# Source terms replicated first in ScalarE's round; loops turned every twelve groups; steering numbers loaded for three groups at a time

### Which function is being tuned?

```python
h = (x @ W).reshape(n, HEADS, C)                       # HEADS = 4, C = 64
a_src = einsum('nhc,hc->nh', h, att_src); a_dst = einsum('nhc,hc->nh', h, att_dst)
logits = a_src[src] + a_dst[dst]                       # 50000 edges and one own edge for each node
logits = where(logits >= 0, logits, 0.2 * logits)
ex = exp(logits - seg_max[dst])
out = segment_sum((ex / denom[dst])[:, :, None] * h[src], dst)
x = x + relu(out.reshape(n, 256) + bias)
```

### What does the change do?

On ScalarE `replicate` moves from behind `weigh` to the head of the step. All three looping engines turn their loop every 12 groups instead of every 6 (3 turns and 8 groups unrolled behind them, where it was 7 turns and 2 groups). VectorE and TensorE load their steering numbers for three groups in one load, in every third group; VectorE's number of blocks and its "redo" number become one number, so its load brings 2 per group, TensorE's 1.

```diff
+ROUND = 12
-            plan = sb(st, "plan", [1, NG * 4], I32)
+            plan = sb(st, "plan", [1, NG * 2], I32)
+            plan_pe = sb(st, "plan_pe", [1, NG], I32)
...
                 for m in range(first, SLOTS3):
-                    step(m, m % SLOTS6, m // SLOTS6)
-                ring(eng, SLOTS3, NG - 2, step, SLOTS6)
+                    step(m, m % ROUND, m // ROUND)
+                ring(eng, SLOTS3, NG - 2, step, ROUND)
...
                 def step(m, c, i):                       # ScalarE
+                    x, s, r = at(m, c, i, 2, SLOTS6)
+                    if there(x):
+                        replicate(x, s, r, at(m, c, i, 2, 2)[1])
                     x, s, r = at(m, c, i, 2, SLOTS3)
                     if there(x):
                         distances(x, s, r, at(m, c, i, 2, 2)[1])
...
                         weigh(g, s, at(m, c, i, -1, SLOTS6)[1])
-                    x, s, r = at(m, c, i, 2, SLOTS6)
-                    if there(x):
-                        replicate(x, s, r, at(m, c, i, 2, 2)[1])
...
-                def turn_maxima(x, s6):                  # TensorE
-                    pe.load([spans[s6], redo], plan[0:1, bass.ds(x * 4 + 1, 2)])
-                    many = pe.snap(redo, min_val=1, max_val=2)
+                def turn_maxima(x, r):
+                    if r % 3 == 0:
+                        n = min(3, NG - x) if isinstance(x, int) else 3
+                        pe.load(odds[r % SLOTS6:r % SLOTS6 + n], plan_pe[0:1, bass.ds(x, n)])
+                    many = odd(r)
...
-                done(dve.tensor_copy(pl[:, :, 1], ra[:, :, 2]), wait=False)
-                done(dve.tensor_scalar(pl[:, :, 2], down[:], 1.0, None, ALU.add))
+                done(dve.tensor_scalar(plan_pe[:], ra[:, :, 2], 2.0, None, ALU.is_ge))
+                done(dve.tensor_tensor(plan_pe[:], plan_pe[:], down[:], ALU.max))
+                done(dve.tensor_scalar(plan_pe[:], plan_pe[:], 1.0, None, ALU.add))
+                done(dve.tensor_copy(pl[:, :, 1], plan_pe[:]))
...
-                def seek(x, s, s2, s6):                  # VectorE
-                    dve.load([lows[s6], spans[s6], redos[s6]], plan[0:1, bass.ds(x * 4, 3)])
-                    many = redo_of(s6)
+                def seek(x, s, s2, r):
+                    if r % 3 == 0:
+                        n = min(3, NG - x) if isinstance(x, int) else 3
+                        dve.load([h for k in range(n) for h in (lows[r + k], odds[(r + k) % SLOTS6])],
+                                 plan[0:1, bass.ds(x * 2, n * 2)])
+                    many = odd(r)
```

More of the change, by code:

```diff
@@ L1349, in at @@
             def at(m, c, i, shift, slots):
-                return m + shift, (c + shift) % slots, i * (SLOTS6 // slots) + (c + shift) // slots
+                return m + shift, (c + shift) % slots, i * (ROUND // slots) + (c + shift) // slots
             def there(g):
@@ L1471, in _ @@
                 turned = pe.alloc_register("pe_turned")
-                spans = [pe.alloc_register(f"pe_spans{k}") for k in range(SLOTS6)]
-                redo = pe.alloc_register("pe_redo")
+                odds = [pe.alloc_register(f"pe_odd{k}") for k in range(SLOTS6)]
                 for r in (gave, extra, turned):
@@ L1486, in spread, with odd @@
                     mm.then_inc(s_z, 1)
-                def turn_maxima(x, s6):
-                    pe.load([spans[s6], redo], plan[0:1, bass.ds(x * 4 + 1, 2)])
-                    many = pe.snap(redo, min_val=1, max_val=2)
+                def odd(r):
+                    return pe.snap(odds[r % SLOTS6], min_val=1, max_val=2)
+                def turn_maxima(x, r):
[3 more added lines that the diff above has]
+                    many = odd(r)
                     pe.wait_ge(s_u, x + 1)
@@ L1499, in turn_maxima, with give_am @@
                             pe.reg_add(turned, turned, 1)
-                def give_am(g, s, s2, s6):
-                    many = pe.snap(spans[s6], min_val=1, max_val=NT)
+                def give_am(g, s, s2, r):
+                    many = odd(r)
                     pe.wait_ge(s_amw, g + 1)
@@ L1518, in give_am, with sum_group @@
                             pe.reg_add(gave, gave, 1)
-                def sum_group(g, s, s6):
-                    many = pe.snap(spans[s6], min_val=1, max_val=NT)
+                def sum_group(g, s, s6, r):
+                    many = odd(r)
                     pe.wait_ge(s_exg, g + 1)
@@ L1537, in step @@
                     if there(g):
-                        sum_group(g, s, at(m, c, i, -2, SLOTS6)[1])
+                        sum_group(g, s, at(m, c, i, -2, SLOTS6)[1], (c - 2) % ROUND)
                     g, s, r = at(m, c, i, -1, SLOTS3)
                     if there(g):
-                        give_am(g, s, at(m, c, i, -1, 2)[1], at(m, c, i, -1, SLOTS6)[1])
+                        give_am(g, s, at(m, c, i, -1, 2)[1], (c - 1) % ROUND)
                     if there(m + 1):
-                        turn_maxima(m + 1, at(m, c, i, 1, SLOTS6)[1])
+                        turn_maxima(m + 1, (c + 1) % ROUND)
                     if there(m + 2):
@@ L1574, in _ @@
                 done(dve.tensor_tensor(down[:], down[:], of_sub[0:1, :, 6], ALU.max))
-                pl, ra = (t[:].rearrange("p (g f) -> p g f", f=4) for t in (plan, ranges))
+                pl, ra = (t[:].rearrange("p (g f) -> p g f", f=f) for t, f in ((plan, 2), (ranges, 4)))
                 done(dve.tensor_copy(pl[:, :, 0], ra[:, :, 0]), wait=False)
-                done(dve.tensor_copy(pl[:, :, 1], ra[:, :, 2]), wait=False)
-                done(dve.tensor_scalar(pl[:, :, 2], down[:], 1.0, None, ALU.add))
+                done(dve.tensor_scalar(plan_pe[:], ra[:, :, 2], 2.0, None, ALU.is_ge))
+                done(dve.tensor_tensor(plan_pe[:], plan_pe[:], down[:], ALU.max))
+                done(dve.tensor_scalar(plan_pe[:], plan_pe[:], 1.0, None, ALU.add))
+                done(dve.tensor_copy(pl[:, :, 1], plan_pe[:]))
                 done(dve.tensor_single_scalar(lim[:, :, 0], first, 5, ALU.arith_shift_right))
@@ L1605, in _, with low_of, odd @@
                 shrunk = dve.alloc_register("dve_shrunk")
[L1606 to L1616, removed]
+                lows = [dve.alloc_register(f"dve_low{k}") for k in range(ROUND)]
+                odds = [dve.alloc_register(f"dve_odd{k}") for k in range(SLOTS6)]
+                def low_of(r):
+                    return dve.snap(lows[r], min_val=0, max_val=NT - 1)
+                def odd(r):
+                    return dve.snap(odds[r % SLOTS6], min_val=1, max_val=2)
                 for r in (gave, extra, sought, turned, redone, shrunk):
@@ L1658, in turn_beyond @@
                         dve.reg_add(turned, turned, 1)
-                def seek(x, s, s2, s6):
-                    dve.load([lows[s6], spans[s6], redos[s6]], plan[0:1, bass.ds(x * 4, 3)])
-                    many = redo_of(s6)
+                def seek(x, s, s2, r):
[3 more added lines that the diff above has]
+                                 plan[0:1, bass.ds(x * 2, n * 2)])
+                    many = odd(r)
                     dve.wait_ge(s_off, x + 1)
@@ L1679, in seek @@
                     with dve.If(many > 1):
-                        lo = low_of(s6)
+                        lo = low_of(r)
                         w = dve.snap(redone)
@@ L1705, in merge @@
                 def merge(m, c, i):
-                    many = redo_of(c)
+                    many = odd(c)
                     lo = low_of(c)
@@ L1710, in merge @@
                         flying = [(m + d, (c + d) % SLOTS3) for d in (-3, -2) if there(m + d)]
-                        los = [low_of((c + d) % SLOTS6) for d in (-3, -2) if there(m + d)]
+                        los = [low_of((c + d) % ROUND) for d in (-3, -2) if there(m + d)]
                         w = dve.snap(shrunk)
@@ L1741, in merge, with window_am @@
                         raise_top(AM, AH, lo, m, half).then_inc(s_mg, 1)
-                def window_am(g, s, s6):
-                    many = spans_of(s6)
-                    lo = low_of(s6)
+                def window_am(g, s, r):
+                    many = odd(r)
+                    lo = low_of(r)
                     ws = Done(dve, s_as, g * 6)
@@ L1789, in logits, with weigh @@
                     dve.tensor_tensor(lgv, lrv[:, :, 0:HEADS], lrv[:, :, HEADS:AH], ALU.subtract).then_inc(s_lg, 1)
-                def weigh(g, s, s6):
-                    many = spans_of(s6)
+                def weigh(g, s, s6, r):
+                    many = odd(r)
                     dve.wait_ge(s_ex, g + 1)
@@ L1810, in weigh, with add @@
                             dve.reg_add(extra, extra, 1)
-                def add(g, s, s6):
-                    lo = low_of(s6)
+                def add(g, s, r):
+                    lo = low_of(r)
                     dve.wait_ge(s_mm, g + 1)
@@ L1832, in step @@
                     if there(before):
```

(8 more changed lines are left out.)

### What does the profiler show before the change?

The page is one execution under the profiler, slowest core; times in us unless marked ns, Lnnn a source line. Parts: engine busy times, 40 slices in busy tenths (PEclk is TensorE's granted clock), DMA queues, the critical chain, the costliest instruction groups (busy, mean ns, idle before and its releaser), DMA issues. The chain is left out here.

```text
span 2193.6 us, 29471 instructions
## 1 busy us (share of the span) xinstructions
PE 1304.4 (59%) x6300; PEld 1073.1 (49%) x6301; DVE 1098.3 (50%) x3338; ACT 543.2 (25%) x1474; POOL 886.2 (40%) x1059
## 2 busy tenths in 40 slices
PE   1653556565562637999910347667667766109993
PEld 0222444354441626888810236556556655109993
DVE  4885121212124173333346757767776777762225
ACT  0210000000000242222200125445545554403441
POOL 0006777777771002222254057766666661000000
PEclk9876867768765558999965677787787878659997
DMA  2003333333333801111122145544444541010001
GB/s 83 24 29 95 105 105 105 104 105 105 105 104 121 287 13 45 57 57 57 55 71 61 44 141 152 147 142 136 139 137 134 146 137 55 1 48 0 0 0 59
DMA packets 102302, 192.52 MB, mean 88 GB/s; under 512 B 19455, under 2 KB 56314, under 8 KB 102175
## 3 DMA queue, kind: packets, MB, share of 16 engines
q0 software_dynamic: 42816, 117.78, 19.1%
q1 hardware_dynamic: 47038, 56.81, 8.2%
q10 hardware_dynamic: 12320, 16.78, 2.2%
HBM read 168.43 MB, written 22.85 MB: 87 GB/s over the span
## 5 line engine op out<-in xcount | busy, mean ns | idle before, releaser
L447 PE MATMUL banks<-G,S 128*128 128x257 f32 (+1 forms) x1568 | 497.0, 486 | 247.1 <-DMA G<-t_neigh,src_i 192.3
L447 PEld LDWEIGHTS banks<-G,S 128*128 128x128 f32 x1568 | 387.4, 254 | 346.7 <-issue 181.4
L419 POOL DMA_INDIRECT G<-t_neigh,src_i x392 | 373.4, 953 | 289.1 <-ACTq L459 169.9
L419 POOL DMA_INDIRECT G<-t_gat,src_i x392 | 373.1, 952 | 224.5 <-issue 109.7
L1484 PE MATMUL banks<-ident,a_rep 128*128 128x128 f32 x784 | 164.9, 396 | 154.2 <-ACT a_rep L1432 154.2
L455 DVE SCALAR_TENSOR_TENSOR acc<-banks,turn_low,acc 128x257 f32 (+1 forms) x98 | 47.7, 487 | 375.5 <-PE banks L447 369.5
L1484 PEld LDWEIGHTS banks<-ident,a_rep 128*128 128x128 f32 x784 | 152.0, 298 | 158.8 <-ACT a_rep L1432 142.0
L166 ACT ACTIVATE rstd<-rstd 128x25 f32<-128x25 f32 x6 | 1.4, 225 | 694.3 <-DVE rstd L159 694.3
L2046 POOL COPY xin_g<-XN 128x256 f32 (+1 forms) x25 | 9.9, 397 | 301.4 <-PE banks L2063 164.8
L964 POOL COPY ti<-token 128x1 int32 x58 | 10.6, 183 | 283.4 <-DVE xT_f L1057 142.6
L1033 ACT ACTIVATE hT_f<-banks,B1T 128x128 f32<-128x128 f32 x232 | 72.7, 364 | 202.5 <-PE banks L984 202.5
(11 more groups left out here) (332 smaller groups left out, 2024.1 us busy)
## 6 DMA issues: line engine op xcount, KB each, us to landing
W<-in_L_ffn_w ACTq DMA_DIRECT2D x2, 8192.0 KB, 38.6
srow<-t_slot SPq DMA_DIRECT2D x49, 256.0 KB, 3.9
drowb<-t_rel SPq DMA_DIRECT2D x49, 256.0 KB, 3.4
t_moe<-yout SPq DMA_DIRECT2D x58, 128.0 KB, 1.8
G<-t_neigh,src_i POOLq DMA_INDIRECT x392, 2.7
G<-t_gat,src_i POOLq DMA_INDIRECT x392, 2.9
t_gat<-HL SPq DMA_DIRECT2D x25, 130.0 KB, 1.9
t_neigh<-HS SPq DMA_DIRECT2D x25, 128.0 KB, 1.7
```

The costliest lines, as they stand in the source:

```text
L419: pool.indirect_dma_start(into[s][:, k * pitch:k * pitch + width], None, table, bass.IndirectOffsetOnAxis(ap=src_i[:, g * GT + k:g * GT + ...
L447: mm = pe.matmul(bank[:, 0:width], S[:, k * P:(k + 1) * P], rows_[:, k * width:(k + 1) * width], start=(k == 0), stop=(k == GT - 1))
```

### How long did it take before?

| | |
|---|---|
| median of 3 runs | 2197.26 us |
| profiled execution, its own time | 2195.82 us |
| its span in the trace | 2193.6 us |
| instructions | 29471 |
| PE busy | 1304.4 us (59%) |
| DVE busy | 1098.3 us (50%) |
| ACT busy | 543.2 us (25%) |
| POOL busy | 886.2 us (40%) |
| mean granted TensorE clock | 0.77 |
| first and last start of the row weighting (L1798, 49 times) | 1318.1 and 1869.9 us |

### What did the forecast say?

VectorE was taken to set the attention loop's pace, at 11.5 us a group. Loads 27 us, turns 16 and replicating first 2 make 45; less 4 for collisions leaves 41 us: 2156 us, range 2141 to 2175.

### What happened to the run time?

The kernel now needs 1.1% less time.

| | before | after |
|---|---|---|
| median | 2197.11 us (2195.34 to 2200.08, 4 runs) | 2174.56 us (2171.35 to 2175.69, 4 runs) |
| ratio, 95% interval | | 0.9894 [0.9877, 0.9911] |
| span of the profiled execution | 2193.6 us | 2172.7 us |
| first row weighting starts | 1318.06 us | 1324.89 us |
| first to last weighting | 551.80 us | 521.74 us |

The change saves 22.5 us, a little over half of the 41 us that were forecast; 2174.6 us lies just under the upper end of the range. The loop over the groups became 30.1 us shorter, but it starts 6.8 us later.

What follows compares the result with a forecast made beforehand.

Steps and rivals of the forecast that it cites:

- the term for replicating first: TensorE's sum in the attention loop: with a_rep made earlier on ScalarE, 2 us of the 12 us waited for am_e saved.
- With a_rep ready earlier the sum starts at once: TensorE's spreading ended 0.66 us behind the weighting the sum also needs; with earlier a_rep the sum would not wait for it.
- is what keeps TensorE from becoming the new limit: Replicating first on ScalarE was to keep TensorE from setting the pace once VectorE's round is about 1 us shorter.
- The turns: VectorE waits 4.0 us at each return of the loop; four fewer returns save 16 us.
- The loads: Ahead of VectorE's seek: 0.95 us per load, dropped in some 32 of 49 groups, less 3 us for larger loads; net 27 us.
- The collisions: VectorE's shorter round, 10.6 us, against GpSimd's floor of 9.9 us per group and against TensorE: 4 us lost.

### Why was the prediction right in its direction, and the gain only a little over half of the forecast?

The prediction said that VectorE sets the pace of the attention loop, that loading the steering numbers for three groups at a time would give 27 us and the fewer turns of the loop 16 us, that ScalarE's replicating of `a_rep` at the head of its step would give 2 us, and that collisions would cost 4 us: 41 us. The kernel gained 22.5 us.

**The main cause of the missing gain is the term for replicating first.** It was put at plus 2 us and is minus 18.9 us: with the replicating back behind the making of the weights (the old order), and nothing else undone, the kernel takes 2155.67 us instead of 2174.56. Of the 18.8 us between the two traces, 12.8 us arise from the third weighting on, and 5.6 us before it.

- The 12.8 us: with `a_rep` early, TensorE's spreading of it leaves its place directly ahead of the sum of the weighted rows, and TensorE rests 2.9 us (mean) before each sum. In most sums the granted clock is then 0.50 for over 3 us, and the mean sum takes 5.28 us instead of the 4.29 us with the old order. VectorE, faster by the dropped loads, waits for `am_e`, which comes behind the sum: 14.8 us in the 43 groups between the first and the last three, all of it behind the 35 slow sums, against 4.4 us with the old order. A kernel in which each spreading is done twice, only to fill the rest, has a mean sum of 3.88 us, nearly all of them 3.67 to 3.78 us, and takes 2156.89 us. So it is the rest and the clock, and not the gathers or the sum's place in the order. By the Trainium skill's page "TensorE: Matmul & The Clock Gate", Part 1, "the default state is throttled, and activity releases the throttle"; the traces here agree in part, with 0.50 in a sum behind a rest of 2.69 us and 1.00 in one behind a rest of 0.94 us. But eight of the 43 sums of the changed kernel took 3.77 to 3.78 us at 1.00 behind rests of 2.76 to 3.12 us. So the length of the rest alone does not decide it, and what else does is not shown here.
- The 5.6 us: at the start each weighting waits until the rows of the group three further on have been gathered (ScalarE waited 8.88 us for such a gather ahead of its first weights). With the old order in the five steps ahead of the loop only, the first weighting came 5.6 us earlier and the third only 0.9 us, since a wait of 7.03 us for a gather stood in the sixth step; the kernel still takes 2174.55 us.

**The step that failed** is the sentence "With a_rep ready earlier the sum starts at once." It nearly does, 0.5 us (mean) after the end of the weighting instead of 1.4 us, but how long TensorE's sum takes was left as it was. The durations in the trace before contradicted that: the spreading took 2.46 us in one group and 3.78 us in the one before it, and sums took from 3.67 to 5.04 us. The granted clock stood in the profile and played no part in the working.

**That the new order "is what keeps TensorE from becoming the new limit"** is the other way round. With it VectorE waits 23.0 us for `am_e`; without it, and with the loads gone, 14.2 us.

**The turns** were right in mechanism and a little small: with the twelve-group turn alone the six stops at the loop's return became two, 24.0 to 7.4 us, which is 16.6 us where 16 were forecast. The loop as a whole became 20.4 us shorter in the trace, as smaller stops fell too, and the time fell by 23.7 us against the 2199.48 us that the kernel before took beside it, with 17 to 27 us as the interval. The Trainium skill ("Runtime: NRT & Kernel Launch", Instruction fetch mechanics) says that a taken branch to a target outside the instructions at hand has to fetch them first. The trace agrees as far as it goes, with a stop of about 4 us at each return and none in the unrolled groups; that the stop is such a fetch, no run shows.

**The loads** were right in mechanism and too large: the kernels with the twelve-group turn and the old order, without and with the joined loads, take 2175.81 and 2155.67 us, which is 20.1 us instead of 27. A group without a load mostly stands 0.1 to 0.3 us ahead of the search for the maxima (`seek`) instead of 1.21, which is the 0.9 to 1.0 us that were assumed. A group with a load of six numbers stands 1.65 us (mean; 1.24 to 1.87), where 0.19 us more than 1.21 was given; 16 such groups cost 7 us and not 3.

**The collisions**, put at 4 us, came near their size with TensorE alone: with the old order, VectorE's wait for `am_e` rose from 11.4 to 14.2 us when the loads went. With GpSimd's 9.9 us per group none shows: without the stops at the turn, the mean distance between weightings is 10.48 us with the old order and 10.36 us with the doubled spreading.

Why the new order looked harmless in the kernel before: there it costs only 1.9 us (ratio 1.0013, 1.0003 to 1.0023), since the load of 1.2 us in VectorE's round covers the longer sum (5.18 us): the loop from first to last weighting is as long with it as without, 551.9 and 551.8 us, and the wait for `am_e` is 13.3 instead of 12.0 us. It became expensive only beside the part of the change that took this cover away. The tail behind the last weighting (326.1 against 323.7 us) lay between 323.3 and 325.7 us in the traces with the old order, with the doubled spreading and with the turn alone; where these differences come from was not tried.

### What carries over to other kernels?

Before moving work to an earlier place on an engine, ask what it stood in front of: on TensorE a piece of work that nobody waits for can be what brings the clock up for the one that everybody waits for. Time the parts of a joint change apart and together; an ordering that costs 1.9 us beside slow loads cost 18.9 us once they were gone. And in an engine that works in order, a step put at the head can make the work behind it wait for data that only the next groups need.

### What did the runs show of the hardware?

- More work was faster: 784 further matrix instructions in a rest of TensorE made the kernel 17.7 us faster, mainly through sums of 3.88 instead of 5.28 us.
- A rest does not always bring the low clock: behind rests of about 2.7 to 3.1 us most sums took over 5.1 us, and eight of 43 took 3.77 to 3.78 us with a granted clock of 1.00.
- The mean granted clock misleads. In the loop it is 0.80 before and 0.85 after, while the mean sum is 4.18 us before and 5.28 us after.
- VectorE stands longer for a load of more registers, as far as two sizes can tell: about 0.9 us for three numbers and 1.35 us for six, taken over the 0.3 us of a group with none. The Trainium skill ("Runtime: NRT & Kernel Launch", Instruction fetch mechanics) puts the register loads that the runtime adds to a program at about 0.2 us for each register; these loads, of numbers in SBUF, are another case and come to 0.30 and 0.23 us for each.
- A loop's return costs VectorE about 4 us, and a body of twelve groups has no stops of that size inside it.
